# Softmax sums of the last four heads taken on ScalarE from the scores, and their outputs divided before the projection without turning them back

## The edit

The group of the last four heads of the second query tile no longer goes through `keep`, `oback` and `onorm`. ScalarE takes the exponential of their scores a second time, unturned, with a sum along each row (`head_sum`); VectorE takes the reciprocals; four products with the identity spread these over 32 rows for each head, and ScalarE copies them to SBUF. When the last `pv` is done, VectorE multiplies it by the spread reciprocals (`share`), and a product with a padded copy of the last 32 rows of the projection's weights (`wp_last`, one tile of 128 columns more in the `wide` load) is added in PSUM to the projection of the other 12 heads. The other heads of that tile are turned back in two parts, of two groups and of one. `flip` 5, the turn of the first normalised tile, moves behind the last `pv`, and three `warm` steps, of 3, 6 and 2 transposes, are gone.

```diff
-KEEPS = [(0, 0, NJ), (1, 0, NJ - 1), (1, NJ - 1, NJ)]
+KEEPS = [(0, 0, NJ), (1, 0, NJ - 2), (1, NJ - 2, NJ - 1)]
+O_PARTS = KEEPS + [(1, NJ - 1, NJ)]
+TURNED_HEADS = [H, H - ROWS_OF_HEADS]
...
-WARM = {"oback": 3, "oturn": 6, "oproj": 2, "oadd": 2, "stat": 3, "rsqrt": 5, "scale": 5, "flip": 4}
+WARM = {"oadd": 2, "stat": 3, "rsqrt": 5, "scale": 5, "flip": 4}
...
-             (8, 2): [("flip", 5), ("flip_high", 5), ("flip_low", 5), ("whole", 5)],
-             (9, 1): [("oback", *KEEPS[1]), ("onorm", *KEEPS[1])]}
+             (8, 1): [("oback", *KEEPS[1]), ("onorm", *KEEPS[1])], (9, 1): [("oback", *KEEPS[2]), ("onorm", *KEEPS[2])]}
+    sums = {(7, 0): [("head_sum", 0), ("head_sum", 1)], (7, 1): [("head_sum", 2)], (8, 0): [("head_sum", 3), ("inverse",)]}
...
-                steps += [("turn", n), ("exp", n), ("turn", n + 1), ("exp", n + 1)]
+                steps += [("turn", n), ("exp", n), ("turn", n + 1), ("exp", n + 1)] + sums.get((g, half), [])
...
-        steps += aside.get((g, 2), [])
+        steps += aside.get((g, 2), []) + [("spread_inverse",)] * (g == 8)
     last = QT - 1
-    tail = [("oback", *KEEPS[2]), ("onorm", *KEEPS[2]), ("oturn", last), ("oturned", last), ("function", 2), ("oproj", last), ("oadd", last),
-            ("stat", 5 + last, last), ("variance", 5 + last), ("rsqrt", 5 + last), ("scale", 5 + last), ("flip", 5 + last),
-            ("flip_high", 5 + last), ("flip_low", 5 + last), ("whole", 5 + last)]
+    tail = [("oturn", last), ("share",), ("oturned", last), ("oproj", last), ("flip", 5), ("flip_high", 5), ("last_oproj",), ("oadd", last),
+            ("function", 2), ("stat", 5 + last, last), ("variance", 5 + last), ("flip_low", 5), ("whole", 5), ("rsqrt", 5 + last), ("scale", 5 + last),
+            ("flip", 5 + last), ("flip_high", 5 + last), ("flip_low", 5 + last), ("whole", 5 + last)]
...
+            def inverse():
+
+                dve.wait_ge(s_head_sum, ROWS_OF_HEADS)
+                nc.vector.reciprocal(head_sums[:, 1, :], head_sums[:, 0, :]).then_inc(s_recip, 1)
+
+            def share():
+
+                dve.wait_ge(s_inverse_copy, 1)
+                dve.wait_ge(s_pv, GROUPS)
+                nc.vector.tensor_tensor(o_last, bank[:, O_BANK[-1], (NJ - 1) * P:NJ * P], o_inverse, ALU.mult).then_inc(s_o_last, 1)
...
+            def head_sum(row):
+                n = QT * H - ROWS_OF_HEADS + row
+                act.wait_ge(s_low[n % 2], n // 2 + 1)
+                if row:
+                    act.wait_ge(s_head_sum, row)
+                nc.scalar.activation(aside_exp[:], scored(n), ACT.Exp, scale=-1.0,
+                                     accum_out=head_sums[:, 0, row:row + 1]).then_inc(s_head_sum, 1)
+
+            def inverse():
+                act.wait_ge(s_inverse, 1)
+                nc.scalar.copy(o_inverse, bank[:, INVERSE_BANK, 0:P]).then_inc(s_inverse_copy, 1)
...
             def oturn(qt):
+                m = TURNED_HEADS[qt]
                 pe.wait_ge(s_on, (1, len(KEEPS))[qt])
-                nc.tensor.transpose(bank[:, OTURN_BANK[qt], 0:P], on[:, qt].rearrange("p h d -> p (h d)"),
+                nc.tensor.transpose(bank[0:m * HD, OTURN_BANK[qt], 0:P], on[:, qt, 0:m].rearrange("p h d -> p (h d)"),
                                     ident[:]).then_inc(s_ot, 1)
 
+            def spread_inverse():
+
+                pe.wait_ge(s_sc, QT * H)
+                pe.wait_ge(s_recip, 1)
+                for row in range(ROWS_OF_HEADS):
+                    ins = mm(bank[VW * row:VW * (row + 1), INVERSE_BANK, 0:P], head_sums[:, 1, row:row + 1].broadcast_to([P, VW]), ident[:],
+                             start=True, stop=True)
+                ins.then_inc(s_inverse, 1)
+
             def oproj(qt):
+                m = TURNED_HEADS[qt] * HD
                 pe.wait_ge(s_onT, qt + 1)
-                if qt:
-                    pe.wait_ge(s_xnT, 3)
-                mm(bank[:, OPROJ_BANK[qt], 0:D], onT[:, qt, :], wp, start=True, stop=True).then_inc(s_y2, 1)
+                ins = mm(bank[:, OPROJ_BANK[qt], 0:D], onT[0:m, qt, :], wp[0:m], start=True, stop=(qt == 0))
+                if qt == 0:
+                    ins.then_inc(s_y2, 1)
+
+            def last_oproj():
+
+                pe.wait_ge(s_o_last, 1)
+                mm(bank[:, OPROJ_BANK[QT - 1], 0:D], o_last, wp_last, start=False, stop=True).then_inc(s_y2, 1)
```

More of the change, by code:

```diff
@@ L107 @@
 SMALL_AT = [sum(SMALL_WIDTHS[:i]) for i in range(len(SMALL_WIDTHS) + 1)]
-WIDE_AT = [i * D for i in range(7)]
+WIDE_AT = [i * D for i in range(8)]
 PAIRS = H // 2
-KEEPS = [(0, 0, NJ), (1, 0, NJ - 1), (1, NJ - 1, NJ)]
+KEEPS = [(0, 0, NJ), (1, 0, NJ - 2), (1, NJ - 2, NJ - 1)]
+O_PARTS = KEEPS + [(1, NJ - 1, NJ)]
+TURNED_HEADS = [H, H - ROWS_OF_HEADS]
 TH_RING, G_RING, GC_RING, DOWN_LAG = 3, 8, 4, 6
@@ L176, in norm_steps @@
     return [("stat", n, t) for t in NORMS[n]] + [("variance", n), ("rsqrt", n), ("scale", n)]
-DOT_BANK, TURN_BANK, O_BANK, OBACK_BANK, OTURN_BANK, OPROJ_BANK = 0, 4, (6, 7, 6), (6, 0, 1), (6, 2), (6, 3)
+DOT_BANK, TURN_BANK, O_BANK, OBACK_BANK, OTURN_BANK, OPROJ_BANK, INVERSE_BANK = 0, 4, (6, 7, 6, 0), (6, 7, 6), (6, 2), (6, 5), 1
 LATE_FLIP_BANK, COOL_BANK = 3, 4
 LATE_PIECE_BANKS = (1, 2, 3)
-WARM = {"oback": 3, "oturn": 6, "oproj": 2, "oadd": 2, "stat": 3, "rsqrt": 5, "scale": 5, "flip": 4}
+WARM = {"oadd": 2, "stat": 3, "rsqrt": 5, "scale": 5, "flip": 4}
 def head_steps():
@@ L211, in head_steps @@
             steps += [("keep", *part) for part in KEEPS if part[0] * NJ + part[2] - 1 == g - 2]
-        steps += aside.get((g, 2), [])
+        steps += aside.get((g, 2), []) + [("spread_inverse",)] * (g == 8)
     last = QT - 1
-    tail = [("oback", *KEEPS[2]), ("onorm", *KEEPS[2]), ("oturn", last), ("oturned", last), ("function", 2), ("oproj", last), ("oadd", last),
-            ("stat", 5 + last, last), ("variance", 5 + last), ("rsqrt", 5 + last), ("scale", 5 + last), ("flip", 5 + last),
-            ("flip_high", 5 + last), ("flip_low", 5 + last), ("whole", 5 + last)]
+    tail = [("oturn", last), ("share",), ("oturned", last), ("oproj", last), ("flip", 5), ("flip_high", 5), ("last_oproj",), ("oadd", last),
+            ("function", 2), ("stat", 5 + last, last), ("variance", 5 + last), ("flip_low", 5), ("whole", 5), ("rsqrt", 5 + last), ("scale", 5 + last),
+            ("flip", 5 + last), ("flip_high", 5 + last), ("flip_low", 5 + last), ("whole", 5 + last)]
     for step in tail:
-        steps += [("warm", WARM[step[0]], COOL_BANK)] if step[0] in WARM else []
+        steps += [("warm", WARM[step[0]], COOL_BANK)] if step[0] in WARM and step != ("flip", 5) else []
         steps.append(step)
@@ L351, in build_program @@
         wide = sb("wide", [P, WIDE_AT[-1]])
-        wq, wk, wv, wp, bv, bp = (wide[:, c0:c1] for c0, c1 in zip(WIDE_AT, WIDE_AT[1:]))
+        wq, wk, wv, wp, bv, bp, wp_last = (wide[:, c0:c1] for c0, c1 in zip(WIDE_AT, WIDE_AT[1:]))
         bks = sb("bks", [P, 1]); pick_of = sb("pick_of", [P, 2, NJ, 2, P], F32R)
@@ L390, in build_program @@
         onT = flat[:, on_at + QT * D:on_at + QT * D + QT * P].rearrange("p (t q) -> p t q", t=QT)
+        o_last, o_inverse = (flat[:, on_at + 2 * QT * D + i * P:on_at + 2 * QT * D + (i + 1) * P] for i in range(2))
+        head_sums = sb("head_sums", [P, 2, ROWS_OF_HEADS]); aside_exp = sb("aside_exp", [P, KEYS[-1][1]])
         oT = th[:].rearrange("p n w -> p (n w)")[:, 0:NJ * P].rearrange("p (j q) -> p j q", j=NJ)
@@ L419, in build_program @@
         s_shares = [[sem(f"s_shares{j}_{group}") for group in range(2)] for j in range(NJOBS)]
+        s_head_sum, s_recip, s_inverse, s_inverse_copy, s_o_last = (
+            sem(f"s_{n}") for n in ("head_sum", "recip", "inverse", "inverse_copy", "o_last"))
         block = ctx.enter_context(nc.Block())
@@ L838, in onorm @@
                 n, heads = KEEPS.index((qt, j0, j1)), slice(4 * j0, 4 * j1)
-                o = bank[:, OBACK_BANK[n], :].rearrange("p (h d) -> p h d", h=H)[:, heads]
+                o = bank[:, OBACK_BANK[n], :].rearrange("p (h d) -> p h d", d=VW)[:, heads]
                 dve.wait_ge(s_oback, n + 1)
@@ L872, in _ @@
             steps = {"low_part": low_weights, "stat": stat, "variance": variance, "scale": scale, "flip_low": flip, "gating": gating,
-                     "hidden": hidden, "add": add, "proj": proj, "pick": pick, "piece": piece, "relr": relr_steps, "v": values, "score": score, "low": low, "onorm": onorm, "oadd": oproj}
+                     "hidden": hidden, "add": add, "proj": proj, "pick": pick, "piece": piece, "relr": relr_steps, "v": values, "score": score, "low": low, "onorm": onorm, "inverse": inverse, "share": share, "oadd": oproj}
             for kind, *i in STEPS:
@@ L1008, in oturn @@
                 act.wait_ge(s_ot, qt + 1)
-                nc.scalar.copy(onT[:, qt, :], bank[:, OTURN_BANK[qt], 0:P]).then_inc(s_onT, 1)
+                m = TURNED_HEADS[qt] * HD
```

(29 more changed lines are left out.)

## The computation

```python
# x: (4, 512, 128); H = 16 heads of HD = 8; D = 128
x = x + 0.5 * moe_ffn(layernorm(x))          # 8 experts, top 2, and a shared one
x = x + attention(layernorm(x))
x = x + 0.5 * moe_ffn(layernorm(x))

# attention
q, k, v = split(x @ qkv_w.T + qkv_b)         # (b, 16, n, 8) each
logits = einsum('bhqd,bhkd->bhqk', q, k) / sqrt(8)
pos = learned relative logits from q and rel_emb, -1e8 beyond +-99 tokens
probs = softmax(logits + pos, axis=-1)
out = einsum('bhqk,bhkd->bhqd', probs, v)    # -> (b, n, 128)
return out @ proj_w.T + proj_b
```

## Where the time went without the edit

| | |
|---|---|
| time, median of 3 runs | 163.37 us (163.16 to 164.89) |
| the profiled execution: its time, its span | 162.91 us, 161.1 us |
| spans of the 8 cores, granted TensorE clock | 160.5 to 161.1 us, 0.994 to 1.000 |
| busy: PE, PEld, DVE, ACT, POOL | 152.5, 129.0, 89.7, 85.4, 84.1 us |
| chain that ended last | PE 89%, DVE 6%, ACT 2%, issue 2% |

### Its profile

How to read it: one execution, slowest core, us unless ns; L and a number is a source line. 1 busy time by engine, 2 the same in 40 slices (tenths; PEclk the granted TensorE clock), 3 DMA queues, 4 the chain that set the end, 5 groups by cost and what they waited for, 6 DMA issues and landing times.

```text
span 161.1 us, 3315 instructions; the slowest of 8 cores (160.5 to 161.1 us)
## 1 busy us (share of the span) xinstructions
PE 152.5 (95%) x1085; PEld 129.0 (80%) x1085; DVE 89.7 (56%) x282; ACT 85.4 (53%) x210; POOL 84.1 (52%) x114
## 2 busy tenths in 40 slices
PE   7998899999999998999999999999999899999991
PEld 7887788888888797999995786557767799999970
DVE  0449664666997367445343269888823393434321
ACT  3375575587544744577424583646664355544420
POOL 4573399999557946555550204644410106568650
PEclk9999999999999999999999999999999999999999
DMA  3899996600000030019697999993000000430001
GB/s 69 225 301 314 350 333 190 134 0 4 2 0 0 30 106 0 0 78 404 130 340 216 298 409 179 219 287 125 0 6 0 0 0 6 93 39 4 0 0 33
DMA packets 7556, 19.83 MB, mean 123 GB/s; under 512 B 828, under 2 KB 3700, under 8 KB 7412
## 3 DMA queue, kind: packets, MB, share of 16 engines
q1 hardware_dynamic: 6976, 18.89, 38.1%
q10 hardware_dynamic: 564, 0.74, 2.3%
HBM read 14.09 MB, written 5.53 MB: 122 GB/s over the span
## 4 chain that ended last, share of the span: by engine, by line
PE 89%; DVE 6%; ACT 2%; issue 2%; POOL 0%; DVEq 0%; POOLq 0%; ACTq 0%
PE bank L1127 22%; PE bank L1085 12%; PE bank L1089 11%; PE bank L1086 11%; PE bank L1220 7%; PE bank L1242 5%; PE bank L1048 4%; PE bank L1040 3%; PE bank L1186 2%; PE bank L1207 2%; PE bank L1104 2%; DVE xn L702 1%; PE bank L1161 1%; PE bank L1162 1%; PE bank L1152 1%
## 5 line engine op out<-in xcount | busy, mean ns | idle before, releaser
L637 POOL TENSOR_TENSOR g<-g,weight 128x256 f32<-128x256 f32 (+1 forms) x66 | 54.1, 837 | 31.2 <-PE bank L1127 10.8
L1085 PE MATMUL bank<-xhi,w_hi 128*128 128x256 f32 (+1 forms) x144 | 54.5, 378 | 1.1 <-ACT xhi L888 1.0
L909 ACT ACTIVATE th<-bank 128x256 f32<-128x256 f32 (+1 forms) x72 | 29.7, 412 | 36.2 <-PE bank L1089 34.9
L776 DVE TENSOR_TENSOR g<-th,bank 128x256 f32<-128x256 f32 (+1 forms) x66 | 29.5, 453 | 32.6 <-ACT th L909 30.6
L1127 PE MATMUL bank<-g,w 128*128 128x256 f32 (+1 forms) x144 | 46.5, 411 | 0.0
L1089 PE MATMUL bank<-xlo,w_hi 128*128 128x256 f32 (+1 forms) x144 | 42.7, 296 | 0.0
L1086 PE MATMUL bank<-xhi,w_lo 128*128 128x256 f32 (+1 forms) x144 | 42.6, 296 | 0.0
L1085 PEld LDWEIGHTS bank<-xhi,w_hi 128*128 128x128 f32 x144 | 26.9, 186 | 5.6 <-issue 1.1
L1086 PEld LDWEIGHTS bank<-xhi,w_lo 128*128 128x128 f32 x144 | 26.9, 187 | 3.2 <-issue 0.2
L1089 PEld LDWEIGHTS bank<-xlo,w_hi 128*128 128x128 f32 x144 | 26.8, 186 | 0.3 <-DVE xlo L708 0.3
L1127 PEld LDWEIGHTS bank<-g,w 128*128 128x128 f32 x144 | 22.7, 189 | 1.5 <-issue 0.6
(11 more groups left out here) (110 smaller groups left out, 200.4 us busy)
## 6 DMA issues: line engine op xcount, KB each, us to landing
rel_rows<-band SPq DMA_DIRECT2D x8, 656.0 KB, 7.4
band<-rel_rows SPq DMA_DIRECT2D x8, 656.0 KB, 7.3
band<-w_in SPq DMA_DIRECT2D x4, 384.0 KB, 7.9
sc<-pick_in SPq DMA_DIRECT2D x1, 1024.0 KB, 15.1
weight<-shares SPq DMA_DIRECT2D x2, 512.0 KB, 5.8
w<-w_in SPq DMA_DIRECT2D x2, 384.0 KB, 10.2
weight<-shares ACTq DMA_DIRECT2D x1, 712.0 KB, 6.6
band<-w_in SPq DMA_DIRECT2D x1, 512.0 KB, 10.8
```

The lines of the kernel that those rows point to most:

```text
L637: nc.gpsimd.tensor_tensor(gc[0:m, at, 0:w], g[0:m, n % G_RING, 0:w], weight[0:m, UNITS[u][0][0], 0:w], ALU.mult).then_inc(s_gc, 1)
L776: nc.vector.tensor_tensor(to, th[0:m, n % TH_RING, 0:w], h3, ALU.mult).then_inc(s_g, 1)
L909: nc.scalar.activation(th[0:m, n % TH_RING, 0:w], bank[0:m, b1, c1:c1 + w], ACT.Silu).then_inc(s_th, 1)
L1085: mm(out, hi_w[:, cols], hi_x, start=True, stop=False)
```

## Measured

Faster: a run takes 0.6% less time than it did.

The changed kernel took 162.63 us, the median of 21 runs, where the kernel before, in 21 runs of its own, took 163.65 us. The ratio is 0.994, 95% interval [0.9921, 0.9959]: 0.7 to 1.3 us faster, about 1.0 us.

A forecast was written before the change was run, and what follows sets the result against it. TensorE bounds the stretch up to the last value product, then latency of short steps does; 1.0 us leaves the path, about 0.5 comes back, so about 0.5 us faster: 162.9 us, range 162.2 to 163.8.

The forecast's parts named there:

- all else as unchanged: Rest of the kernel: beyond the terms named, nothing changes; the table load and rest of the flip's work fit beside the add and statistics.
- What leaves the path: Last value product to residual add: 2.53 us before, about 1.5 us after, so 1.0 us less.
- The division of the last group: Behind the last value product: takes about 0.30 us, like the add, and runs beside turn, copy and projections.
- What comes back: Ahead of the last value product: ScalarE's added work makes that product end some 0.3 to 0.7 us later.
- The room on ScalarE: ScalarE at the last exponentials: idle for 0.76 + 0.49 + 0.49 = 1.74 us, which the new work can fill.
- forecast 2.3 to 2.8: ScalarE's new work in us: four summing exponentials of about 0.5 to 0.6 each, one more keep of 0.27 to 0.44.
- The prediction's 0.3 for that: TensorE before the last value product: regains about 0.3 us by one group turned back and flip (0.26) moved, despite spread (0.36).

## Review

### Why the prediction was right

**The cause.** The change made the kernel 1.0 us faster (162.63 us after, 163.65 before; ratio 0.994 [0.9921, 0.9959]) because less stands between the last value product and the residual add: 1.54 us instead of 2.53 in the chain that ended last. In the kernel before, the last group's product had to be copied out, turned back and divided before the turn, copy and projection could begin. In the changed kernel the other twelve heads are ready when the last product ends, and the division of the last four runs beside their turn and copy. Moving the flip alone, with all filler kept, gave nothing (ratio 0.9993 [0.9968, 1.0017]), so the move of the flip is not the gain.

**The shorter path holds only together with the dropped filler.** The prediction said nothing of the three warm steps that go (11 transposes); it took all else as unchanged. That was a step it missed, and that the time came out in its range all the same was luck in this respect. Taken out of the kernel before alone, these steps made it 0.9 us slower (1.0057 [1.0035, 1.0079]): behind the last product TensorE then ran in short pieces between waits (on core 2 it was busy for 1.14 of 2.40 us), and on 3 of 8 cores of the profiled execution the granted clock fell from 1.00 to 0.50, 2.4 to 1.2 GHz. The 19 transposes left in the tail took 3.74 us instead of 2.24 and became the path. Put back into the changed kernel, 8 of the 11 made the time that of the kernel before (0.9996 [0.9971, 1.002]): 6 of them stood on the path with 0.65 us. So this filler was free and needed in the kernel before, since it lay in waits. In the changed kernel the only wait of TensorE between the last product and the projections is one of 0.35 us for the copy, and behind the projections the 19 transposes that the change keeps start at once:

```profile
122.78 2.24 PE L1071 MATMUL bank<-ident 128*128 128x128 f32 x19
...
121.50:124.00 2.50, 2.15 (x20) 1.96 (x19) 1.14 (x6) 1.49 (x3) 0.00 (x0) 1.00 0.00 0
```

TensorE is busy for 2.15 of 2.50 us there, about half of it with these 19, and the clock stays at 1.00 without the other 11. Whether it would stay without the 19 no run shows. The Trainium skill, "TensorE: Matmul & The Clock Gate", section "What's actually happening", has the clock at either 1.2 or 2.4 GHz by how busy the engine has lately been; the fall measured here agrees, with 0.50 and 1.00 as the levels.

**What leaves the path: forecast 1.0 us, measured 0.99.** Turn, copy, projection, flip and second projection were put at about 1.5 us; the chain has 1.54. The division of the last group took 0.29 us beside them, as said.

**What comes back: forecast 0.3 to 0.7 us, measured 0.11.** The forecast was that the four sums and a further copy fill ScalarE's idle time and more, so that the last exponentials come 0.6 to 1.0 us late, that TensorE makes good about 0.3 us, and that the last product comes late by the rest. Counted from the turn of scores of rows 26 and 27, the last pair of exponentials came 0.34 us late (3.50 against 3.16 us) and the last product 0.11 us late (5.96 against 5.85). This term was too large, and with it the forecast of 0.5 us faster was half of what came.

Two things were wrong in it. The room on ScalarE was undersized: the prediction took the idle times shown, 0.76 + 0.49 + 0.49 = 1.74 us. But a pair of exponentials shown with 0.87 us lets the next instruction start after 0.74 to 0.76 us (114.34 to 115.10 in the changed kernel). From the first to the last of the last four pairs the kernel before has 119.06 - 114.69 = 4.37 us; less three times 0.75, the room is 2.12 us. The new work filled 1.14 + 0.46 + 0.25 + 0.61 = 2.46 us of start-to-start time (forecast 2.3 to 2.8), waits within it included. The Trainium skill, "ScalarE: Activation LUTs", section "What ACT_TABLE_LOAD costs", says that ACTIVATEs back to back overlap by about 93 ns; the trace has 0.48 + 0.49 - 0.87 = 0.10 us between two exponentials.

And the delay of the last pair is not all the sums' doing. That 2.46 - 2.12 gives 0.34 us is no proof of it: where no idle time is shown, the two must agree. With the sums left out, the last pair still comes 3.38 us after the turn on core 2, against 3.15 in the kernel before and 3.48 with the sums, and waits 0.71 us for TensorE. So the sums delay it by 0.10 us. Most of the rest goes with TensorE's own order, where turning two groups back (0.37 us) now stands ahead of the last turn of scores; the prediction had no term for that.

**How the 0.11 us come about.** A turn of scores waits for the exponentials two rows earlier. The first two sums take 1.14 us between two pairs, so the next pair starts 0.69 us after the turn of rows 26 and 27 (116.24 - 115.55) instead of 0.43 (116.33 - 115.90), and the turn behind it takes 0.92 us instead of 0.81. With the sums left out it takes 0.81 us again, the last product comes 0.11 us earlier, and the kernel's ratio stays as it was (0.9947 [0.9919, 0.9974]). All else in TensorE's order cancels: 0.37 us more for turning two groups back, 0.15 less in the last turn, which no longer has to wait (0.66 for 0.81), 0.22 for the spread in place of 0.26 for the flip, 0.63 instead of 0.60 in the first half of the last product, 0.26 instead of 0.48 for turning one group back instead of three. With the 0.11 that sums to 0.10 us. Behind the last exponentials TensorE makes good 0.23 us of it. The prediction's 0.3 for that was near, though its own terms (0.26 for the flip, 0.2 to 0.3 for the two groups, less 0.36 for the spread) give 0.1 to 0.2. With the sums done twice the last product came 2.2 us later. So the four sums filled ScalarE's room almost exactly.

### What to carry to other kernels

In a tail of short dependent steps, count from the last large product to the next, and take from that path all that can be worked out beforehand on an engine with room; measure the room by start-to-start distances, since the idle time shown leaves out the overlap of neighbouring instructions, and look in TensorE's order for what else holds the next step back: here 0.34 us of delay on ScalarE came with 0.11 us at the last product. Filler that keeps TensorE's clock up belongs to the waits around it: whoever removes a wait has to look at the filler in it, and whoever removes filler has to look at the granted clock of every core, for the slowest decides. Test such a pair of edits apart: here dropping the filler alone lost 0.6%, shortening the path with 8 of the 11 transposes kept gave nothing that the time shows, and both together gave 0.6%.

### What the runs showed of the hardware

- In the kernel before with eleven transposes taken out, some cores went to half clock and others did not, in the same execution and with the same instructions: cores 2, 4 and 5 showed 0.988 or 0.989 as their mean and spans of 161.8 to 162.1 us, the other five 0.995 or more and 160.5 to 161.2 us. The busy time does not tell them apart: from 121.6 to 124 us TensorE was busy for 1.14 us on core 2 and 1.47 on core 4, which fell, and for 1.12 on cores 0 and 1, which stayed at 1.00. On core 2 the clock was back at 1.00 at 127.4 us, in the run of 19 transposes that began at 124.01.
- In the profiled execution of the changed kernel with filler put back, cores 0, 1 and 7 showed a granted clock of 0.95, neither 0.50 nor 1.00, in every stretch read from 20 to 140 us, on core 0 also in stretches of 0.3 us. Their spans were 161.7 to 161.9 us, those of the others 160.3 to 160.9. It began long ahead of the transposes put back; its cause is open.
- Reading the accumulator of a ScalarE sum shows as an instruction of its own of 0.19 to 0.23 us; with it, a summing exponential of 128x328 takes 0.46 to 0.66 us from its start to the next instruction's start: 0.46 where a plain copy followed, 0.48 where another exponential did, 0.66 where the next sum waited for this one, and 0.61 ahead of the last pair.
